# Output weight groups behind the first projections, prototype weights turned inside the fold, the second mixture stage begun in unit 1

**Profile.** How to read it: one execution, slowest core, us unless ns; L and a number is a source line. 1 busy time by engine, 2 the same in 40 slices (tenths; PEclk the granted TensorE clock), 3 DMA queues, 4 the chain that set the end, 5 groups by cost and what they waited for, 6 DMA issues and landing times. The chain is left out here.

```text
span 433.8 us, 11296 instructions; the slowest of 8 cores (426.9 to 433.8 us)
## 1 busy us (share of the span) xinstructions
PE 372.7 (86%) x3621; PEld 276.6 (64%) x3621; DVE 222.8 (51%) x682; ACT 243.8 (56%) x877; POOL 160.3 (37%) x224
## 2 busy tenths in 40 slices
PE   4998899889969997999687487969879999989986
PEld 4574556578646766746464465548468877867765
DVE  2363475745654576466873484465243244354353
ACT  1245678868676786487732134654236575767222
POOL 5360147865444466268550111432021111232020
PEclk9987679999999997799999879995989999999999
DMA  5760221221541552210000000000000000000000
GB/s 147 150 188 16 69 64 45 56 64 38 145 147 33 175 137 51 51 48 3 0 2 2 0 0 2 3 2 2 0 2 3 2 2 2 5 2 2 3 24 26
DMA packets 21305, 18.54 MB, mean 43 GB/s; under 512 B 7808, under 2 KB 16320, under 8 KB 20992
## 3 DMA queue, kind: packets, MB, share of 16 engines
q1 hardware_dynamic: 18368, 13.63, 12.6%
q10 hardware_dynamic: 2880, 4.19, 3.2%
HBM read 7.32 MB, written 2.62 MB: 23 GB/s over the span
## 5 line engine op out<-in xcount | busy, mean ns | idle before, releaser
L1526 POOL TENSOR_TENSOR latent_p<-latent_p,latent_rinv 128x512 f32<-128x512 f32 (+1 forms) x96 | 83.6, 899 | 79.9 <-DVE latent_rinv L1387 79.9
L1468 ACT ACTIVATE latent_p<-bank,latent_nmax 128x128 f32<-128x128 f32 (+3 forms) x128 | 67.4, 539 | 16.1 <-DVE latent_nmax L1382 15.6
L1382 DVE TENSOR_REDUCE latent_nmax<-bank 128x1 f32<-128x384 f32 (+3 forms) x88 | 54.5, 636 | 21.8 <-PE bank L1615 21.7
L1613 PE MATMUL bank<-latent_stack,q_stack 128*128 128x128 f32 (+3 forms) x128 | 52.2, 460 | 13.4 <-ACT latent_p L1468 8.5
L1862 POOL TENSOR_TENSOR local_p<-local_p,local_rinv 128x256 f32<-128x256 f32 x32 | 19.8, 619 | 84.7 <-DVE local_rinv L1910 83.9
L1625 PE MATMUL bank<-ident,latent_p 128*128 128x128 f32 x320 | 45.2, 284 | 4.9 <-POOL latent_p L1526 3.0
L2010 ACT ACTIVATE local_p<-bank,local_nmax 128x65 f32<-128x65 f32 x128 | 38.6, 325 | 11.9 <-DVE local_nmax L1905 11.9
L1476 ACT COPY latent_pT<-bank 128x512 f32<-128x512 f32 x56 | 32.3, 593 | 20.8 <-PE bank L1625 20.4
L1625 PEld LDWEIGHTS bank<-ident,latent_p 128*128 128x128 f32 x320 | 36.8, 148 | 7.9 <-issue 7.4
L1613 PEld LDWEIGHTS bank<-latent_stack,q_stack 128*128 128x128 f32 x128 | 26.5, 210 | 23.3 <-issue 22.9
L388 PE MATMUL bank<-expert_w,moe_xnT 128*128 128x512 f32 x64 | 36.0, 671 | 2.0 <-ACT moe_wT L346 1.1
(11 more groups left out here) (241 smaller groups left out, 745.3 us busy)
## 6 DMA issues: line engine op xcount, KB each, us to landing
q_stack<-q_high SPq DMA_DIRECT2D x56, 64.0 KB, 2.0
q_stack<-q_low SPq DMA_DIRECT2D x56, 64.0 KB, 2.0
Wqk<-in_L_attn_w_qkv SPq DMA_DIRECT2D x2, 512.0 KB
products_per_g<-fold_buf ACTq DMA_DIRECT2D x1, 1024.0 KB, 5.3
rows_per_h<-products_per_g ACTq DMA_DIRECT2D x1, 1024.0 KB, 7.3
products_per_h<-fold_buf ACTq DMA_DIRECT2D x1, 1024.0 KB, 4.7
x_res<-in_L_attn_x_bld SPq DMA_DIRECT2D x2, 256.0 KB, 3.7
expert_w<-in_L_ffn_expert_w SPq DMA_DIRECT2D x1, 512.0 KB, 8.4
```

The source lines that it names most:

```text
L1382: nc.vector.tensor_reduce(self.nmax[:, u % 2, j0:j1], self.scored(u, beat), AX.X, ALU.max, negate=True).then_inc(self.mx.sem, 1)
L1468: nc.scalar.activation(self.p[:, u % self.PBUFS, j, 0:n], self.scored(u, beat)[:, j - j0, :], ACT.Exp, bias=self.nmax[:, u % 2, j:j + 1], ...
L1526: last = nc.gpsimd.tensor_tensor(pu, pu, bc(self.rinv[:, u % 4, j:j + 2], 2, end - start), ALU.mult)
L1613: nc.tensor.matmul(bank[:, j - j0, :], self.qS[:, (b * NG + g) % 2, j, qb * P:(qb + 1) * P], self.latS[:, b, 0:(qb + 1) * P], start=True, ...
```

**Starting point.**

| what | value |
|---|---|
| time, median of 3 runs | 435.04 us (432.95 to 436.51) |
| profiled execution | 435.42 us, span of its slowest core 433.8 us |
| TensorE matmul busy | 372.7 us, 86% |
| ScalarE / VectorE / GpSimd busy | 243.8 / 222.8 / 160.3 us |
| local attention | its first piece in the chain that ended last starts at 244.03 us |

**Task.**

```python
# x: (16, 512, 128); rows normed ahead of every stage
x = x + 0.5 * moe(ln(x))        # 8 experts, gate softmax, those under 0.1 dropped
x = x + latent_attn(ln(x))      # 16 heads of 64, keys and values from a latent of 32, causal
x = x + 0.5 * moe(ln(x))
x = x + 0.5 * proto(ln(x))      # 32 prototypes, nearest 2, rank-16 maps B, A
x = x + local_attn(ln(x))       # windows of 80 keys and a first one, heads mixed by w_th
x = x + 0.5 * proto(ln(x))

def latent_attn(x):
    q = einsum('bld,dhk->blhk', x, Wq)
    lat = x @ Wkv_down
    k = einsum('blc,chk->blhk', lat, Wk_up)
    v = einsum('blc,chk->blhk', lat, Wv_up)
    a = softmax(causal(einsum('bqhd,bkhd->bhqk', q, k) / 8))
    return einsum('hdo,bqhd->bqo', Wout, einsum('bhqk,bkhd->bqhd', a, v))
```

**Patch.** Group 6 of the head moves behind the first projections, and so does group 5, which stood ahead of the transposes of the normed rows; ScalarE copies both after the exponentials of unit 0. The three prototype groups leave the head: their sources now lie in the buffer of the fold's rows, TensorE turns them at ticks 2, 5 and 8 of the fold, ScalarE copies them one tick later, and VectorE's square of them moves to tick 12. The second mixture stage begins with 4 slots ahead of the units and not 16, and its 65 ticks are spread over 69 slots and not 81. It still ends before step 8.

```diff
@@ -740,8 +740,8 @@
 
 
     WARM_FIRST = 9
-    BANK = (7, 0, 2, 5, 6, 1, 7, 6, 2, 1)
-    BEFORE = 6
+    BANK = (7, 0, 2, 5, 6, 6, 7)
+    BEFORE = 5
     MIXTURE_PE, MIXTURE_ACT = 36, 40
 
     def __init__(self, nc, m, a, latent, weights):
@@ -769,10 +769,11 @@
         self.T0q = carve(p, P, NC * P).rearrange("p (c n) -> p c n", c=NC)
         self.T0kv = carve(p, P, 2 * NC * LD).rearrange("p (c n) -> p c n", c=2 * NC)
         self.T0k, self.T0v = self.T0kv[:, 0:NC, :], self.T0kv[:, NC:2 * NC, :]
-        self.Bn = carve(p, P, NR).rearrange("p (c n) -> p c n", n=P)
         at = 0
-        self.An = carve(pT, P, NR)
-        self.protos = carve(pT, NPROTO, P)
+        self.Bn = carve(m.rows, P, NR).rearrange("p (c n) -> p c n", n=P)
+        self.An = carve(m.rows, P, NR)
+        self.protos = carve(m.rows, NPROTO, P)
+        at = 0
         self.causal = carve(pT, P, P)
         self.window = carve(pT, P, 2 * HG * KW).rearrange("p (a h k) -> p a h k", a=2, h=HG)
         self.back = carve(pT, P, NPROTO).bitcast(mybir.dt.int32)
@@ -803,12 +804,13 @@
         self.proto_transposes = [(m.protoT[:, :], [self.protos], all_proto),
                                  (m.BT[:, :, :], [self.Bn[:, c, :] for c in range(NR // P)], all_proto),
                                  (m.AT[:, :, :], [self.An[:, c * P:(c + 1) * P] for c in range(NR // P)], all_proto)]
-        self.groups = len(self.transposes) + 4 + len(self.proto_transposes)
+        self.groups = len(self.transposes) + 4
+        self.turned, self.turned_sb = sem("proto_weights_transposed"), sem("proto_weights_copied")
         m.first_loaded = (self.first_loaded, 16 * len(self.first_loads))
         m.gate_loaded = (self.gate_loaded, 16 * len(self.gate_loads))
         m.queries_ready = (self.copied, 5)
         m.down_loaded = (self.down_loaded, 16)
-        m.prepared, m.masks_ready = (self.copied, self.groups), (self.masks_ready, 4)
+        m.prepared, m.masks_ready = (self.turned_sb, len(self.proto_transposes)), (self.masks_ready, 4)
 
     def bank(self, n):
         return self.m.banks[self.BANK[n]]
@@ -879,16 +881,37 @@
     def vector(self, dve, side):
         side.finish()
 
+    def as_copied(self, group, bank):
+
+        dst, srcs, _ = group
+        src = bank[:, 0:sum(x.shape[0] for x in srcs)]
+        return src.rearrange("p (c n) -> p c n", c=len(srcs)) if len(dst.shape) == 3 else src
+
+    def copy_prototypes(self, act, n):
+
+        act.wait_ge(self.turned, n + 1)
+        self.nc.scalar.copy(self.proto_transposes[n][0], self.as_copied(self.proto_transposes[n], self.m.side[n % 2])).then_inc(self.turned_sb, 1)
+
+    def turn_prototypes(self, pe, n):
+
+        nc, m = self.nc, self.m
+        _, srcs, loaded = self.proto_transposes[n]
+        rows = srcs[0].shape[0]
+        pe.wait_ge(*loaded)
+        if n == 0:
+            pe.wait_ge(*m.side_free_for_fold)
+        elif n >= 2:
+            pe.wait_ge(self.turned_sb, n - 1)
+        for j, src in enumerate(srcs):
+            last = nc.tensor.transpose(m.side[n % 2][:, j * rows:(j + 1) * rows], src, m.ident[0:rows, 0:rows])
+        last.then_inc(self.turned, 1)
+
     def scalar_groups(self, act):
 
         nc, m = self.nc, self.m
 
         def copy_transposes(n, group):
-            dst, srcs, _ = group
-            src = self.bank(n)[:, 0:sum(x.shape[0] for x in srcs)]
-            if len(dst.shape) == 3:
-                src = src.rearrange("p (c n) -> p c n", c=len(srcs))
-            nc.scalar.copy(dst, src).then_inc(self.copied, 1)
+            nc.scalar.copy(group[0], self.as_copied(group, self.bank(n))).then_inc(self.copied, 1)
 
         def copy_queries(n, s):
             Wqk0 = m.Wqk0[:, :].rearrange("p (c s n) -> p c s n", s=2, n=LD)
@@ -906,10 +929,8 @@
                 copy_transposes(n, self.transposes[n])
             elif n < 5:
                 copy_queries(n, n - 3)
-            elif n < 7:
+            else:
                 copy_outputs(n, n - 5)
-            else:
-                copy_transposes(n, self.proto_transposes[n - 7])
         return group
 
     def scalar(self, act, side):
@@ -963,14 +984,10 @@
                 pe.wait_ge(moe.mix.sem, moe.biased(0))
                 queries(n, 1)
             elif n == 5:
-                pe.wait_ge(moe.mix.sem, moe.mixed(0, 3))
                 pe.wait_ge(self.o_loaded, 16)
                 outputs(n, 0)
-            elif n == 6:
+            else:
                 outputs(n, 1)
-            else:
-                pe.wait_ge(self.copied, (5, 3, 6)[n - 7])
-                transpose(n, self.proto_transposes[n - 7])
         return group
 
     def tensor(self, pe, side):
@@ -1090,6 +1107,7 @@
 
     TICKS = 45
     OUT_AT, IN_AT, SQ_AT, MIX_AT, M1_OUT_AT, M1_IN_AT = 0, 13, 20, (26, 28, 30, 32), 35, 44
+    PROTO_AT = (2, 5, 8)
 
     def __init__(self, nc, sb, m):
         self.nc, self.m = nc, m
@@ -1110,9 +1128,10 @@
             if t == 0:
 
                 dve.wait_ge(*m.weights_loaded)
-                dve.wait_ge(*m.prepared)
                 nc.vector.tensor_reduce(m.row_mask[:, :], m.ident[:, :].rearrange("p (g l) -> p l g", l=DL),
                                         AX.X, ALU.add).then_inc(self.mask_done.sem, 1)
+            elif t == 12:
+                dve.wait_ge(*m.prepared)
                 nc.vector.tensor_tensor(m.proto2[:, :], m.protoT[:, :], m.protoT[:, :], ALU.mult).then_inc(self.sq_done.sem, 1)
             elif t == 2:
                 dve.wait_ge(self.mask_done.sem, 1)
@@ -1149,11 +1168,12 @@
         def tick(use, b, t):
             if t == self.SQ_AT:
 
-                pe.wait_ge(*m.side_free_for_fold)
                 pe.wait_ge(self.sq_done.sem, 1)
                 nc.tensor.matmul(m.side[0][:, 0:NPROTO], m.ones[:, :], m.proto2[:, :], start=True, stop=True).then_inc(self.products.sem, 1)
             elif t in self.MIX_AT:
                 mix(self.MIX_AT.index(t))
+            elif t in self.PROTO_AT:
+                m.prepare.turn_prototypes(pe, self.PROTO_AT.index(t))
         return tick
 
     def scalar(self, act):
@@ -1164,6 +1184,8 @@
 
                 act.wait_ge(*m.side_free_for_fold)
                 act.dma_start(self.per_g.rearrange("g d o -> d g o"), m.fold_buf[:, :].rearrange("p (g o) -> p g o", o=D)).then_inc(self.rows_out.sem, 16)
+            elif t - 1 in self.PROTO_AT:
+                m.prepare.copy_prototypes(act, self.PROTO_AT.index(t - 1))
             elif t == self.IN_AT:
                 act.wait_ge(self.rows_out.sem, 16)
                 act.dma_start(m.rows[:, :], self.per_g.rearrange("g (l e) o -> (g l) (e o)", l=DL)).then_inc(self.rows_in.sem, 16)
@@ -1208,10 +1230,10 @@
     PACKS = ({0: (0, 4)}, {0: (0, 2), 2: (2, 4)}, {j: (j, j + 1) for j in range(HG)}, {j: (j, j + 1) for j in range(HG)})
 
     SLOTS = 8
-    PROLOGUE = 16
+    PROLOGUE = 4
     WARM = (0, 7)
     FIRST_STEPS, SWITCH = 8, 22
-    SIDE = (81, 95, 126)
+    SIDE = (69, 95, 126)
     PE_SCORE, PE_TURN_A, PE_TURN_B, PE_ATTEND, PE_PROJECT, PE_OUT = (0, 0, 1, 5), 0, 3, 4, 5, 4
     ACT_EXP, ACT_COPY_A, ACT_COPY_B, ACT_Z, ACT_RAISE = (2, 4, 7, 7), 0, 3, 5, 6
     DVE_MAX, DVE_COPY_A, DVE_COPY_B, DVE_LOWER, DVE_INVERT, DVE_ADD = (1, 3, 3, 7), 2, 5, 6, 2, 0
@@ -1408,13 +1430,11 @@
         norm.vector_var(dve, 0)
         side.tick(4)
         norm.vector_apply(dve, 0, 0)
-        side.tick(5)
         for n in self.FIRST:
             lower(0, n)
             if n == 2:
                 dve.wait_ge(self.low.sem, 1)
                 self.first_copies(nc.vector.tensor_copy, self.ql, (2, 3))
-        side.tick(7)
         for s in range(self.STEPS):
             m.side_steps(side, s)
             for slot in range(self.SLOTS):
@@ -1491,15 +1511,15 @@
         act.wait_ge(self.high.sem, 1)
         self.first_copies(nc.scalar.copy, self.qh, (0, 1))
         group = self.m.prepare.scalar_groups(act)
-        for n in range(self.m.prepare.BEFORE, self.m.prepare.groups):
-            group(n)
-        side.tick(12)
         for s in range(self.STEPS):
             self.m.side_steps(side, s)
             for slot in range(self.SLOTS):
                 for beat in range(HG):
                     if slot == self.ACT_EXP[beat]:
                         exponent(s, beat)
+                if (s, slot) == (0, self.ACT_EXP[0]):
+                    for n in range(self.m.prepare.BEFORE, self.m.prepare.groups):
+                        group(n)
                 if slot == self.ACT_COPY_A:
                     copy_back(self.turns(s - 2)[:2])
                 if slot == self.ACT_Z:
@@ -1601,9 +1621,6 @@
                 pe.wait_ge(*self.stack_written(b * NG + g))
             if u == 0:
                 pe.wait_ge(*m.masks_ready)
-            if u == 1 and beat == 0:
-
-                pe.wait_ge(*m.prepared)
             if u == self.NEAR // P and beat == 0:
                 pe.wait_ge(self.first_rest.sem, self.first_rest.at(0))
             if pack >= self.SBANKS:
@@ -1653,15 +1670,12 @@
```

(9 more changed lines are left out.)

**Estimate beforehand.** The prediction took the head's path to run through TensorE and the query stack, and summed 435.0 - 2.6 (head) + 1.0 (mixture and its waits) + 0.3 (prototype turns) = 433.7. It forecast 433.5 us, range 430.0 to 436.5.

**After the run.** The kernel now needs 1.8% more time.

The changed kernel takes 442.63 us (median of 4 runs, 439.85 to 444.60) against 434.45 us (4 runs) for the kernel before: a ratio of 1.0176, 95% interval 1.0138 to 1.0215. In some executions of every kernel the cores of one die show a lower clock and a longer time; the ratios leave these out.

A forecast was written before the change was run, and what follows sets the result against it.

The forecast's parts named there:

- The head gets about 2.6 us shorter: In the head, transposes, eviction and projections come about 2.6 us earlier, so the first score starts near 41.3, before 43.94.
- Unit 1's exponentials near 49 to 50: On ScalarE, the exponentials of unit 1, at 52.06 before, should start near 49 to 50 us.
- I take 1 us back: Units 1 and 2: 1 us charged for the second mixture's gate products falling there and its transposes' waits on VectorE.
- The two output copies (2.34 us) between unit 0's exponentials and the next queries: ScalarE must copy both output groups there, about 1.17 us each, so not all of the head's gain survives.
- 0.3 us for the prototype turns: In the fold, the turns add about 1.3 us each to TensorE and ScalarE; gaps hide most, 0.3 us charged.
- The strongest slower way: Units 1 to 7: the packed mixture makes TensorE wait some 0.7 us each, turns hit a full stretch, giving 438 us.
- the sum: Whole kernel: 435.0 - 2.6 for the head + 1.0 for the mixture + 0.3 for the turns = 433.7 us.

**Why the prediction was wrong.**

The main cause is the order of work on TensorE between units 0 and 2. The second mixture stage now begins in unit 1, so its transposes and gate products stand between the scores of units 1 and 2. The transposes wait for rows that VectorE norms only behind the queries of the next units, and the gate products wait for ScalarE's copy of these transposes: in the changed kernel TensorE idles 4.37 and 1.10 us there. ScalarE's copies of the two output groups, moved behind the exponentials of unit 0, hold up the same chain. By the medians of the eight cores it took 7.32 us from unit 0 to unit 2 before and 13.14 after.

Four kernels, all with the output groups behind the projections and the prototype turns in the fold, part the two moves (ratio to the kernel before, 95% interval):

| | output copies ahead of unit 0 | output copies behind its exponentials |
|---|---|---|
| mixture begun in the head | 0.9974 (0.9938 to 1.0010) | 1.0109 (1.0005 to 1.0213) |
| mixture begun in unit 1 | 1.0103 (1.0045 to 1.0162) | 1.0176 (1.0138 to 1.0215), the change |

Each move alone makes the kernel slower (for the copies the interval only just leaves out no change), and without both the loss is gone. The mixture's start is the surer of the two: with the copies ahead of unit 0 it moved the ratio clear of both intervals, and moved alone on the kernel before it gave 1.0098 (1.0061 to 1.0135), about 4.3 us.

Point by point:

- **The head gets about 2.6 us shorter: right.** From the norming of the rows to the first score it took 11.12 us after 13.68 (medians of the cores), 2.56 less. That the time itself came at 40.40 and not 41.3 was chance: core 0 began to norm 1.19 us earlier. The two output groups, 1.92 us each in the kernel before, would not both have fitted into the 2.71 us of waiting; they took 1.54 us together, as the granted clock was 1.00 there and not 0.50.
- **Unit 1's exponentials near 49 to 50, after 52.06: the number was luck in part.** They came at 49.72 on core 0, 2.34 us earlier, and 1.19 us of this are its earlier start. From the norming of the rows to these exponentials the medians are 21.51 us before and 20.49 after, 1.0 less and not 2 to 3. Unit 1's scores came at 42.81, after 50.03, and then their row maxima stood behind the queries and the mixture's rows in VectorE's order.
- **"I take 1 us back" for the mixture and its waits: this term failed.** It was sized as work of TensorE that changes its place (0.61 and 1.85 us of gate products). What counts is the order: TensorE didn't pass the gate products, though unit 2's query stack was there (its last DMA was issued by 45.4 us, and these landed in 1.8 us, against scores at 53.49). Where the output copies were out of the way, the cores of kernels with the new start took 10.09 to 10.80 us from unit 0 to unit 2 (median 10.77), all with gate products at the half clock (1.85 us). With the old start, cores whose gate products ran so took 7.90 to 8.80. So the order costs some 2 of the 5.8 us. Half of the cores of the kernel before had these products at the full clock (1.04 us) and took 6.70 to 6.73; no core did with the new start, and whether its waits are the reason was not tried. In the time of the whole kernel, the mixture's start moved the ratio by 1.3% (0.9974 to 1.0103), some 5.6 us; from unit 0 to the first weights of the local attention these two kernels differ by 3.8 us (42.85 and 46.67).
- **The two output copies (2.34 us) between unit 0's exponentials and the next queries: seen, and not priced.** With them ahead of unit 0, where ScalarE waits 2.7 us anyway, units 0 to 2 took 2.3 to 2.4 us less, and the ratio was 1.0103 (1.0045 to 1.0162) where the full change had 1.0176 (1.0138 to 1.0215); as these intervals overlap, the 2.3 us are surer than the share in the end. The prediction named this delay and let TensorE's load at 54 to 59 us hide it; TensorE was busy for only 3.29 of those 5 us. With the mixture in its old place the copies hurt too, by way of two banks that they share with it: 4.87 us of idle time.
- **The later end of the mixture: missed.** From unit 8 to the weights that wait for it 2.45 us before and 3.67 to 3.86 after, and the same 3.67 to 3.86 with the mixture moved alone.
- **0.3 us for the prototype turns: within what was measured.** Alone they gave 1.0030 (0.9990 to 1.0070).
- **The strongest slower way, 438 us by waits of 0.7 us in each of units 1 to 7:** the right part, the wrong form. The large waits came ahead of unit 2, and one at the end of the stage; between units 2 and 8 the loss grew only by 0.54 us on core 0, and by 0.2 in the medians.
- **The clock was not in the sum.** On core 0 the granted clock from 66 to 240 us was 0.97 before and 0.94 after. That is (0.97 - 0.94) x 2 x 174 = 10 us more at 1.2 GHz instead of 2.4, worth at most 5 us by this estimate. By the medians the stretch from the weights to the local attention took 160.9 us before and 163.0 after. The cores of the changed kernel differ there by their clock: two at 0.94 took 166.0 and 166.4 us, two at 0.95 163.4 and 164.0, four at 0.97 or 0.98 162.3 to 162.7. That the clock took the rest of the loss fits these rows, but no run held the clock apart from the waits.

On TensorE's order, the Trainium skill (PSUM — Partial Sum Buffer, Engine vs sequencer instructions) says that matmuls start and complete in program order. The traces agree: in the changed kernel unit 2's first score (53.49) follows the gate products (51.78), with its query stack in place since about 47 us, and it follows them in every other kernel that was run.

On the clock, the Trainium skill (TensorE: Matmul & The Clock Gate, HAM oscillation — how this bites in real kernels) describes a kernel whose waits for DMAs between bursts of matmuls drop the array's clock to half, and counts half of the throttled time as lost. By that count, 10 us more at the half clock would be an estimate of 5 us. The granted clock after unit 8 agrees in part: on core 0 it was 1.00 from 88 to 92 us before and 0.57 after the longer wait, but on two of the eight cores the clock stayed at 1.00 behind the same wait of 1.19 us.

**What to carry to other kernels.**

Where engines follow fixed orders, price a moved stage by what its waits hold up and not by its busy time: list what stands behind each wait in the same engine's order, and follow the chain through the other engines' orders (here TensorE, VectorE, ScalarE and back). A unit that starts earlier is worth nothing if a side stage with inputs from later work stands ahead of the next one. Small copies belong where their engine waits already: the same 2.34 us of ScalarE held up nothing ahead of unit 0, and behind its exponentials they put unit 2 off by 2.32 us. Compare all cores before a row of one core is read as an effect: core 0 alone showed 3.54 us gained in the head, of which 1.19 were its earlier start.

**What the hardware showed that was not expected.**

On most cores the clock carried a local wait on. After the changed kernel's longer wait at unit 8 (1.19 us idle right before 88.32, and 1.69 us busy in the 3.5 us from 84.9 to 88.4, 3.01 before) the granted clock was 0.57 from 88 to 92 us, and eight transposes took 1.94 us, where the kernel before kept 1.00 and took 1.06:

```profile
84.90:88.40 3.50, 1.69 (x19) 1.22 (x12) 2.64 (x7) 2.77 (x9) 3.36 (x5) 0.98 0.00 0
```

The same wait of 1.19 or 1.20 us was there on all eight cores. On six the transposes behind it took 1.68 to 1.94 us, on cores 3 and 4 they took 1.06 with the clock at 1.00. With the mixture moved alone they took 1.06 us on core 0 behind the same wait. So a wait of this size is not always followed by the half clock, not even within one execution.

Also unexpected: with the mixture in the head and the copies ahead of unit 0, core 0 began unit 0 at 40.55 us and unit 2 at 49.35, 3.4 and 2.5 us earlier than before, and the whole kernel gained only 0.3%, within its interval (0.9974, 0.9938 to 1.0010). By the medians of the cores unit 2 was only 0.7 us earlier and unit 8 1.4. After that the clock shows: three of its cores had 0.95 from 66 to 240 us and took 166.6 or 166.7 us from the weights to the local attention, the other five had 0.98 or 0.99 and took 160.4 to 162.9. Why the clock fell on these three was not tried.
